# Loading x and the projection weights already transposed, instead of transposing them on TensorE

## The chip, the core and the metric

The kernel runs on one core of a Trainium2 chip. The metric is the device time of one execution in microseconds; the median of three executions before the change is 810.76. In the profile PE is TensorE (PEld its weight loads), ACT is ScalarE, DVE is VectorE, POOL is GpSimd, and SP is the engine that issues nearly all the DMAs.

## What is computed

One attention layer and one feed-forward layer with two routed experts, each followed by a residual sum and a normalisation. Cut to its core:

```python
# x [4, 1024, 256], 16 heads of 16, causal
qkv = x @ W_attn.T + b_attn                       # W_attn [768, 256]
att = softmax(mask(q @ k.T / sqrt(16) + rel_emb[bucket(i - j)]))
x   = layernorm(x + (att @ v) @ W_proj.T + b_proj)
e   = argmax(x @ gate_w.T)                        # 2 experts, hidden 1024
x   = layernorm(x + relu(x @ w1[e] + b1[e]) @ w2[e] + b2[e]
              + relu(x @ sw1 + sb1) @ sw2 + sb2)
```

## The kernel before

The change lies in the first stage, `project_in`, which computes q, k and v for all 4096 tokens in eight tiles of 512 tokens, numbered 0 to 7 (two to a batch, t = 0 and 1). Every fp32 product is made of three fp32r matmuls (`PRODUCTS`): each operand is split into a high part (rounded, by ACT) and a low part (the rest, by DVE).

For a tile, TensorE transposes the tile of x (`turn`, L648, eight 128x128 transposes into the PSUM tile `slots[:, 0]`), ACT copies the high part to `xt_hi` (L498, `high_x`), and DVE makes `xt_lo` (L548, `low_x`). TensorE then computes four groups of q and k channels, called c0 to c3 here, six matmuls each, into four PSUM banks (L708). ACT adds the bias and takes the high part (`parts`, L517) and squares it for a norm (L522), DVE takes the low part (L594), and SP stores both parts to `qk_d` in HBM, 512 KB for each group (L412, `store_tile`). Between c0 and c1 of a tile TensorE sums the squares of the tile ahead (`norms`, L658 and L660), for which POOL multiplies q by k (`selfs`, L476). After c3 come the transposes of the next tile, and then the 24 matmuls of v (`values`, L670), except in the last two tiles: there the v matmuls of tile 6 are made after tile 7's q and k.

The waits that matter: the `parts` buffer of a tile is that of the tile two before it, so ACT starts on c0 of tile n when all four stores of tile n-2 have landed (`act.wait_ge(stored[t], ...)`). In program order SP issues, for each tile n, the load of x for tile n+2 (L422), the four stores of tile n, and after tiles 1 to 4 two skewed loads of the position bias, `bias_t` (L406, 256 KB each, into 16 partitions). POOL masks the whole of `bias_t` (L483) when the last of those has landed, and then makes the two `selfs` of tile 6. SP loads the first attention unit (L252 and on) when the stores of tiles 0 to 5 have landed.

At the head, TensorE also transposes the eight 128-row blocks of the weights (L687) and the q and k biases (L678); the q and k channels are put from head-major into dimension-major order on the way by ACT (L503) and DVE (L557, L553). Attention (L1155, L1174) and the feed-forward stages follow; their only edited piece is the load of the bias of the hidden layer, `load_b1` (L1288), three DMAs of single floats issued by POOL.

Of the kernel before, what the change touches and what calls it, by code (L numbers as in the profile page):

```python
# [18 lines left out]
P = 128  # L19
# [3 lines left out]
E = 2  # L23
# [100 lines left out]
def build(nc, x, w_attn, b_attn, w_proj, b_proj, rel_emb, gate_w, w1, b1, w2, b2, sw1, sb1, sw2, sb2,  # L124
          buckets, out):
    with ExitStack() as ctx:
# [3 lines left out]
        def dram(name, shape, dt):  # L130
# [31 lines left out]
                          [sb1] + [b1[e] for e in range(E)], divide)  # L162
# [4 lines left out]
        with ExitStack() as held:  # L167
# [12 lines left out]
                               k_st, v_st, q_first, q_second, st_ld, x_tiles, w_attn, b_attn, w_proj, b_proj, rel_emb, buckets)  # L180
# [124 lines left out]
def project_in(nc, keep, ready, slots, o_ps, ident, wp_hi, wp_lo, bp_row, v_all, shared_at, y_at, bias_t, wide, neg_guard, guard_fill, qk_d, guard_d, pad_row, rs_at,  # L305
               k_st, v_st, q_first, q_second, st_ld, x_tiles, w_attn, b_attn, w_proj, b_proj, rel_emb, buckets):


    HG = H // KC
    with ExitStack() as ctx:  # L310
# [8 lines left out]
        stage_w = overlay(nc, "stage_w", [P, 8, C], F32, shared_at)  # L319
        qkb_row = sb("qkb_row", [2 * KC, P]); qkb_perm = sb("qkb_perm", [2 * KC, P])  # L320
# [3 lines left out]
        zeros = overlay(nc, "zeros", [P, B * GUARD * H * T // P], F32, shared_at + 2 * quarter)  # L324
        x_in = overlay(nc, "x_in", [P, TPB, NB, C], F32, shared_at + quarter)
# [13 lines left out]
        ld_w = [sem(f"ld_w{n}") for n in range(4)]  # L339
        ld_small = sem("ld_small"); ld_qkb = sem("ld_qkb"); pool_set = sem("pool_set"); ident_ok = sem("ident_ok")  # L340
        dist_ps = sem("dist_ps"); dist_sb = sem("dist_sb"); dist_out = sem("dist_out"); bias_in = sem("bias_in")
        bias_ok = ready.bias; perm_ok = sem("perm_ok"); qkb_ps = sem("qkb_ps"); qkb_ok = sem("qkb_ok")
        wt_ps = sem("wt_ps"); wt_hi = sem("wt_hi"); wt_lo = sem("wt_lo"); guard_out = sem("guard_out")
        x_ld = [sem("x_ld0"), sem("x_ld1")]
        xt_ps = sem("xt_ps"); xt_h = sem("xt_h"); xt_l = sem("xt_l"); qk_ps = sem("qk_ps")
# [16 lines left out]
        def order(ap, n):  # L362

            return ap.rearrange("p k (d h) -> p k d h", h=HG) if n < 4 else ap

# [3 lines left out]
        def w_place(n):  # L369

            bank = slots[:, 1 + n % 2, n // 2] if n < 4 else o_ps[:, n - 4] if n < 6 else slots[:, 0, n - 6]
            return bank[:, 0:2 * P]

        def as_kept(n):

            src = w_place(n).rearrange("p (k o) -> p k o", k=KC)
            return src.rearrange("p k (h d) -> p k d h", h=HG) if n < 4 else src

        def sync(sp):
            w_rows = w_attn.rearrange("(n p) c -> p n c", p=P)  # L380
# [7 lines left out]
            sp.dma_start(bv_row[:, :], b_attn[2 * C:3 * C].partition_broadcast(P)).then_inc(ld_small, 16)  # L388
            sp.dma_start(bp_row[:, :], b_proj.partition_broadcast(P)).then_inc(ld_small, 16)
            sp.dma_start(x_in[:, 1], x_tiles[:, 1]).then_inc(x_ld[1], 16)  # L390
            sp.wait_ge(pool_set, 1)
            sp.dma_start(guard_d.rearrange("b g h t -> (b g h t)").rearrange("(p n) -> p n", p=P), zeros[:, :]
                         ).then_inc(guard_out, 16)
# [22 lines left out]
            def body(b, before, after):  # L416
                for t in range(TPB):
                    n = TPB * b + t
                    if after:
                        nxt = at_tile(x_tiles, n + TPB)  # L420
# [72 lines left out]
        def scalar(act):  # L493
            def high_x(n, t, waits):
                act.wait_ge(xt_ps, n + 1)
                if waits:
                    act.wait_ge(v_ps, n - 1)
                nc.scalar.activation(xt[0][:, t], slots[:, 0], ACT.Copy).then_inc(xt_h, 1)  # L498

            high_x(0, 0, False)  # L500
            for n in range(8):
                act.wait_ge(wt_ps, n + 1)
                nc.scalar.activation(order(high_of(n), n), as_kept(n), ACT.Copy, scale=scale_of(n)).then_inc(wt_hi, 1)  # L503
            act.wait_ge(qkb_ok, 2)
# [29 lines left out]
        def vector(dve):  # L534
# [11 lines left out]
            def low_x(n, t):  # L546
                dve.wait_ge(xt_h, n + 1)
                dve.tensor_tensor(xt[1][:, t], slots[:, 0], xt[0][:, t].bitcast(F32), ALU.subtract).then_inc(xt_l, 1)  # L548

            def low_w(n):  # L550
                dve.wait_ge(wt_hi, n + 1)
                if n >= KC:
                    dve.tensor_tensor(order(low_of(n), n), as_kept(n), order(high_of(n), n).bitcast(F32), ALU.subtract  # L553
                                      ).then_inc(wt_lo, 1)
                    return
                for k in range(KC):
                    ins = dve.scalar_tensor_tensor(order(low_of(n), n)[:, k], as_kept(n)[:, k], scale_of(n),  # L557
# [1571 lines left out]
```

## Time and profile before

| | before |
|---|---|
| median of three runs | 810.76 us (809.89 to 816.84) |
| profiled execution, its own time | 810.34 us |
| its span in the trace | 808.6 us |
| first stage (start to the first attention matmul) | 99.44 us |
| PE busy, share of the span | 777.2 us, 96% |
| ACT, DVE, POOL busy | 541.2, 510.3, 240.9 us |

The span is the time between the first and last instruction in the trace; the profiled execution's own time is 1.74 us longer, and the median lies 0.42 us above it. The shares are means over stages with different limits, so the first stage has to be read by itself.

### The profile page before, as it was taken

The numbers are of one execution on the slowest core, as the hardware profiler recorded it, in microseconds if no ns is written. First come the engines' busy times: TensorE is split into PE (matmuls) and PEld (weight loads), VectorE is DVE, ScalarE is ACT, GpSimd is POOL, SyncE is SP. The second block draws the span as 40 slices with busy tenths as digits, with TensorE's granted clock in tenths as the row PEclk, the third lists the DMA queues.
The fourth block names the chain that finished last, engine by engine and source line by source line (L and its number), as shares of the span: only waits on it lengthen the run. The fifth ranks groups of instructions, "written<-read, shape, count | busy, mean of one in ns | idle before, by whom it ended". The sixth has DMA issues, their size and how long they took to land.

```text
span 808.6 us, 16215 instructions
## 1 busy us (share of the span) xinstructions
PE 777.2 (96%) x6153; PEld 567.4 (70%) x6153; DVE 510.3 (63%) x1118; ACT 541.2 (67%) x700; POOL 240.9 (30%) x200
## 2 busy tenths in 40 slices
PE   7998999999999999999899999999999999999993
PEld 6886644444444444445798989898999998899992
DVE  4666556667666666666967888976535444554553
ACT  5666499999999999996546555644444545455542
POOL 6224210000020021235154446342622323223332
PEclk9999989999999999999999999999999999999997
DMA  8899798775999798971762112110556343444300
GB/s 240 225 297 288 187 208 138 116 121 99 152 163 135 108 163 152 175 121 30 175 229 71 62 53 71 49 41 27 210 212 230 140 152 121 159 171 167 143 27 29
DMA packets 57927, 114.39 MB, mean 141 GB/s; under 512 B 8019, under 2 KB 35064, under 8 KB 55544
## 3 DMA queue, kind: packets, MB, share of 16 engines
q1 hardware_dynamic: 53048, 100.60, 52.9%
q0 software_dynamic: 4800, 12.73, 4.6%
q8 instruction: 50, 0.82, 0.5%
q14 instruction: 29, 0.24, 0.1%
HBM read 57.75 MB, written 32.49 MB: 112 GB/s over the span
## 4 chain that ended last, share of the span: by engine, by line
PE 84%; DVE 6%; ACT 4%; DMA 2%; issue 2%; SPq 0%; POOLq 0%; POOL 0%; ACTq 0%; DVEq 0%
PE slots L2041 20%; PE o_ps L1174 14%; PE slots L1155 13%; PE slots L2058 11%; PE o_ps L2058 10%; PE slots L708 6%; PE o_ps L670 2%; PE slots L1404 2%; ACT probs L1064 2%; DMA q_second<-guard_d 2%; DVE slots L1121 1%; DVE junk L1796 1%; PE slots L648 1%; PE slots L2023 1%; ACT probs L1066 1%
## 5 line engine op out<-in xcount | busy, mean ns | idle before, releaser
L1064 ACT ACTIVATE probs<-slots 128x1024 f32<-128x1024 f32 x270 | 254.2, 1032 | 2.2 <-DVE slots L1121 0.7
L1121 DVE TENSOR_TENSOR slots<-slots,bias_t 128x512 f32<-128x512 f32 (+1 forms) x288 | 163.5, 607 | 89.8 <-PE slots L1155 88.0
L1947 DVE TENSOR_TENSOR h_lo<-h_f,h_hi 128x512 fp32r<-128x512 f32 (+1 forms) x136 | 95.5, 704 | 105.5 <-PE o_ps L2058 70.0
L1174 PE MATMUL o_ps<-probs,v_st 128*32 128x384 f32 (+3 forms) x1920 | 154.8, 431 | 0.3 <-ACT probs L1064 0.3
L1765 ACT ACTIVATE h_f<-slots,b_cur 128x512 f32<-128x512 f32 (+1 forms) x72 | 47.8, 664 | 88.0 <-PE slots L2041 87.7
L1765 ACT ACTIVATE h_f<-slots,b_c 128x512 f32<-128x512 f32 x64 | 43.9, 686 | 65.8 <-PE slots L2041 63.8
L1769 ACT ACTIVATE h_hi<-h_f 128x512 fp32r<-128x512 f32 (+1 forms) x136 | 84.4, 620 | 4.3
L1155 PEld LDWEIGHTS slots<-q_first,k_st 50*128 50x128 f32 x480 | 38.4, 189 | 57.1 <-ACT probs L1064 37.2
L1174 PEld LDWEIGHTS o_ps<-probs,v_st 128*32 128x32 f32 x1920 | 46.5, 109 | 44.8 <-issue 27.8
L1155 PEld LDWEIGHTS slots<-q_second,k_st 50*128 50x128 f32 x480 | 37.4, 184 | 54.4 <-ACT probs L1064 42.1
L1155 PE MATMUL slots<-q_first,k_st 50*128 50x128 f32 (+3 forms) x480 | 69.8, 375 | 3.7 <-ACT probs L1066 1.6
L1155 PE MATMUL slots<-q_second,k_st 50*128 50x128 f32 (+3 forms) x480 | 68.6, 369 | 1.6 <-DMA q_second<-guard_d 0.8
L1720 POOL DMA_INDIRECT out<-o_out,id_i x32 | 35.6, 1113 | 102.5 <-DVE o_out L1911 95.2
L1003 POOL COPY v_st<-v_all 128x512 f32<-128x512 f32 x16 | 9.7, 619 | 161.8 <-PE o_ps L1174 161.8
L1682 POOL DMA_INDIRECT xs_d<-x,slot_i x32 | 35.8, 1118 | 74.0 <-DVE slot_i L1827 66.7
L1682 POOL DMA_INDIRECT base_d<-base,slot_i x32 | 40.7, 1273 | 46.3 <-DVE base L1889 38.7
L2041 PE MATMUL slots<-x1t_lo,cur_hi 128*128 128x512 f32 (+1 forms) x144 | 43.3, 382 | 0.0
L2041 PE MATMUL slots<-x1t_hi,cur_lo 128*128 128x512 f32 (+1 forms) x144 | 43.3, 382 | 0.0
L2041 PE MATMUL slots<-x1t_hi,cur_hi 128*128 128x512 f32 (+1 forms) x144 | 43.2, 381 | 0.0
L2041 PE MATMUL slots<-x1t_hi,shared_hi 128*128 128x512 f32 x128 | 40.5, 398 | 1.2 <-ACT x1t_hi L1334 1.2
L2058 PE MATMUL slots<-experts_hi,h_hi 128*128 x144 | 41.2, 286 | 0.2
L2058 PE MATMUL slots<-experts_hi,h_lo 128*128 x144 | 40.5, 281 | 0.0
(243 smaller groups left out, 1711.0 us busy)
## 6 DMA issues: line engine op xcount, KB each, us to landing
qk_d<-parts SPq DMA_DIRECT2D x32, 512.0 KB, 9.3
cur_hi<-experts_hi SPq DMA_DIRECT2D x9, 1024.0 KB, 4.8
cur_lo<-experts_lo SPq DMA_DIRECT2D x9, 1024.0 KB, 6.8
k_st<-qk_d SPq DMA_DIRECT2D x32, 256.0 KB
xs_sb<-xs_d SPq DMA_DIRECT2D x8, 528.0 KB, 4.7
x_in<-L_attn_x SPq DMA_DIRECT2D x8, 512.0 KB, 7.9
k_st<-qk_d SPq DMA_DIRECT2D x32, 128.0 KB
q_first<-qk_d SPq DMA_DIRECT2D x16, 256.0 KB
```

Of the source, the lines that this page charges most:

```text
L708: ins = pe.matmul(slots[:, 1 + c // 2, c % 2], wq[w][:, kc, P * c:P * c + P], xt[a][:, t, kc, :], start=(i == 0 and kc == 0), stop=(i == 2 ...
L1064: nc.scalar.activation(dst, src, ACT.Exp).then_inc(exped, 1)
L1121: ins = dve.tensor_tensor(tile, tile, bias_t[:, h0:h0 + 2, first:first + w], ALU.add)
L1155: ins = pe.matmul(slots[:, k % SLOTS, h, col:col + w], k_st[at:at + KROWS, buf, pair, P * j:P * j + P], q_st[buf][at:at + KROWS, pair, q0: ...
L1174: ins = pe.matmul(o_ps[32 * j2:32 * j2 + 2 * D, half, q:q + w], v_st[:, g, j, j2, :], probs[:, (k + j2 // 2) % PBUFS, j2 % 2, col:col + w] ...
L1682: pool.indirect_dma_start(rows[:, :], bass.IndirectOffsetOnAxis(slot_i[:, t % 2, k:k + 1], 0), src[:, k, :], None).then_inc(done, 16)
L1720: pool.indirect_dma_start(out_rows[:, :], bass.IndirectOffsetOnAxis(id_i[:, j % 2, k:k + 1], 0), (o_out if j < EXP_TILES - 1 else y2)[:, k ...
L1765: nc.scalar.activation(h_f[:, q % 2, 0:w], l1_bank[q % 2][:, 0:w], ACT.Relu, bias=bias).then_inc(hf_ok, 1)
L1769: nc.scalar.activation(h_hi[:, n % 3, 0:w], h_f[:, q % 2, 0:w], ACT.Copy).then_inc(hh_ok, 1)
L1947: dve.tensor_tensor(h_lo[:, n % 3, 0:w], h_f[:, q % 2, 0:w], h_hi[:, n % 3, 0:w].bitcast(F32), ALU.subtract).then_inc(hl_ok, 1)
L2041: ins = pe.matmul(l1_bank[q % 2][:, 0:P * blocks(u)], w1_of(u, w)[:, kc, P * q:P * q + P], (xt_hi, xt_lo)[a][:, kc, 0:P * blocks(u)], star ...
L2058: ins = pe.matmul(acc_bank[k], (h_hi, h_lo)[a][:, n % 3, P * k:P * k + P], w2_chunk(u, w, q, e), start=(q == 0 and i == 0), stop=(q == HC ...
```

## The change

The host hands over x as `x_cols` [128, 2, 4096] (channels on partitions), the weights as `w_cols` [256, 1024] with the q and k channels already in the order in which the kernel keeps them, the q and k biases as `qk_cols` [128, 4], and the hidden biases as `b1_cols` [128, 3, 8]. The kernel loads them straight into the layout of the matmuls, and ACT and DVE split them from SBUF. The zero fill of `guard_d` covers the one unit that is not overwritten later (32 KB instead of 512 KB). The original x is still read for the residual sum.

```diff
         def sync(sp):
-            sp.dma_start(x_in[:, 0], x_tiles[:, 0]).then_inc(x_ld[0], 16)
-            sp.dma_start(qkb_row[:, :], b_attn[0:2 * C].rearrange("(n p) -> n p", p=P)).then_inc(ld_qkb, 16)
-            for n in range(3):
-                sp.dma_start(stage_w[:, 2 * n:2 * n + 2, :], w_rows[:, 2 * n:2 * n + 2]).then_inc(ld_w[n], 16)
-            sp.dma_start(stage_w[:, 6:8, :], w_proj.rearrange("(n p) c -> p n c", p=P)).then_inc(ld_w[3], 16)
+            w_parts = w_cols.rearrange("(k p) o -> p k o", p=P)
+            sp.dma_start(x_in[:, 0], x_cols[:, :, 0:TT]).then_inc(x_ld[0], 16)
+            sp.dma_start(w_in[:, :, 0:2 * C], w_parts[:, :, 0:2 * C]).then_inc(ld_w[0], 16)
+            sp.dma_start(qk_bias[:, :], qk_cols).then_inc(ld_qkb, 16)
+            sp.dma_start(w_in[:, :, 2 * C:3 * C], w_parts[:, :, 2 * C:3 * C]).then_inc(ld_w[1], 16)
+            sp.dma_start(x_in[:, 1], x_cols[:, :, TT:2 * TT]).then_inc(x_ld[1], 16)
...
-                        sp.wait_ge(xt_ps, n + 1)
-                        sp.dma_start(x_in[:, t], nxt).then_inc(x_ld[t], 16)
+                        sp.wait_ge(xt_l, n + 1)
+                        sp.dma_start(x_in[:, t], x_cols[:, :, nxt:nxt + TT]).then_inc(x_ld[t], 16)
...
         def scalar(act):
             def high_x(n, t, waits):
-                act.wait_ge(xt_ps, n + 1)
+                act.wait_ge(x_ld[t], 16 * (n // TPB + 1))
                 if waits:
                     act.wait_ge(v_ps, n - 1)
-                nc.scalar.activation(xt[0][:, t], slots[:, 0], ACT.Copy).then_inc(xt_h, 1)
+                nc.scalar.activation(xt[0][:, t], x_in[:, t], ACT.Copy).then_inc(xt_h, 1)
...
             def low_x(n, t):
                 dve.wait_ge(xt_h, n + 1)
-                dve.tensor_tensor(xt[1][:, t], slots[:, 0], xt[0][:, t].bitcast(F32), ALU.subtract).then_inc(xt_l, 1)
+                dve.tensor_tensor(xt[1][:, t], x_in[:, t], xt[0][:, t].bitcast(F32), ALU.subtract).then_inc(xt_l, 1)
...
             dve.wait_ge(ld_qkb, 16)
-            dve.tensor_copy(qkb_perm[:, :].rearrange("n (d h) -> n d h", h=HG),
-                            qkb_row[:, :].rearrange("n (h d) -> n d h", h=HG)).then_inc(perm_ok, 1)
+            dve.tensor_scalar(qk_bias[:, 0:KC], qk_bias[:, 0:KC], float(D) ** -0.5, None, ALU.mult).then_inc(qkb_ok, 1)
             low_x(0, 0)
...
                     if n == 0:
-                        pe.wait_ge(wt_lo, 8)
-                    if t + 1 < TPB:
-                        turn.b = b
-                        turn(n + 1, t + 1)
-                    elif after:
-                        turn.b = b + 1
-                        turn(n + 1, 0)
+                        pe.wait_ge(wt_lo, 6)
...
     def load_b1(pool):
-        for i in range(M):
-            pool.dma_start(b1_c[:, i, :], b1_d[i].rearrange("(k p) -> p k", p=P),
-                         allow_slow_non_contiguous=True).then_inc(ld_b1, 16)
+        pool.dma_start(b1_c[:, :, :], b1_cols).then_inc(ld_b1, 16)
```

The order of the DMAs that SP issues at the head, before (each row a DMA, its destination and source, its shape and what it waits for):

```order
L381 DMA x_in<-L_attn_x 128x4x256
L382 DMA qkb_row<-L_attn_b_attn 4x128
L384 DMA stage_w<-L_attn_W_attn 128x2x256 x3
L385 DMA stage_w<-L_attn_W_proj 128x2x256
L386 DMA bkt<-buckets 32x384
L387 DMA rel<-L_attn_rel_emb 32x16
L388 DMA bv_row<-L_attn_b_attn 128x256
L389 DMA bp_row<-L_attn_b_proj 128x256
L390 DMA x_in<-L_attn_x 128x4x256
L392 DMA guard_d<-zeros 128x1024 [waits pool_set]
L422 DMA x_in<-L_attn_x 128x4x256 [waits xt_ps]
```

And now:

```order
L373 DMA x_in<-x_cols 128x2x512
L374 DMA w_in<-w_cols 128x2x512
L375 DMA qk_bias<-qk_cols 128x4
L376 DMA w_in<-w_cols 128x2x256
L377 DMA x_in<-x_cols 128x2x512
L378 DMA bkt<-buckets 32x384
L379 DMA rel<-L_attn_rel_emb 32x16
L380 DMA bv_row<-L_attn_b_attn 128x256
L381 DMA w_in<-w_cols 128x2x256
L382 DMA bp_row<-L_attn_b_proj 128x256
L384 DMA guard_d<-zeros 16x2x256 [waits pool_set]
L414 DMA x_in<-x_cols 128x2x512 [waits xt_l]
```

The bias of q and k, second before, is third and behind 1 MB instead of 512 KB; x of tile 1 moves from the ninth to the fifth place.

On TensorE, the end of tile 0 and the start of its v matmuls, before (`wt_lo` counts split weight blocks, `x_ld1` the loads of x):

```order
L708 MATMUL slots<-xt_hi,wq_hi 128x512 [waits wt_lo]
L708 MATMUL slots<-xt_hi,wq_hi 128x512
L708 MATMUL slots<-xt_hi,wq_lo 128x512 x2
L708 MATMUL slots<-xt_lo,wq_hi 128x512 x2
L648 MATMUL slots<-ident,x_in 128x128 [waits xt_l,x_ld1,wt_lo]
L648 MATMUL slots<-ident,x_in 128x128 x7
L670 MATMUL o_ps<-wq_hi,xt_hi 128x256 [waits dist_sb]
```

And now:

```order
L664 MATMUL slots<-xt_hi,wq_hi 128x512 [waits wt_lo]
L664 MATMUL slots<-xt_hi,wq_hi 128x512
L664 MATMUL slots<-xt_hi,wq_lo 128x512 x2
L664 MATMUL slots<-xt_lo,wq_hi 128x512 x2
L639 MATMUL o_ps<-wq_hi,xt_hi 128x256 [waits dist_sb,wt_lo]
```

The eight transposes are gone, and with them TensorE's wait for the load of x; it passes to ACT, here at the boundary of tiles 1 and 2, before (`parts_out0` counts the stores of the buffer for even tiles):

```order
L498 ACTIVATE xt_hi<-slots 128x1024 [waits v_ps,xt_ps]
L517 ACTIVATE parts<-slots,qk_bias 128x512 [waits qk_ps]
L522 ACTIVATE squares<-parts 128x512 [waits high_ok]
L517 ACTIVATE parts<-slots,qk_bias 128x512 [waits self_ok,parts_out0,qk_ps]
L522 ACTIVATE squares<-parts 128x512 [waits high_ok,norms_ready]
```

And now:

```order
L490 ACTIVATE xt_hi<-x_in 128x1024 [waits v_ps,x_ld0]
L509 ACTIVATE parts<-slots,qk_bias 128x512 [waits qk_ps]
L514 ACTIVATE squares<-parts 128x512 [waits high_ok]
L509 ACTIVATE parts<-slots,qk_bias 128x512 [waits self_ok,parts_out0,qk_ps]
L514 ACTIVATE squares<-parts 128x512 [waits high_ok,norms_ready]
```

Nothing is moved there; the first row waits for a DMA where it waited for TensorE.

## Rows read from the trace of the kernel before

**Rows 1.** Chain of work that ended last, first stage: start us, us, what.

```profile
10.33 2.85 PE slots L708 x12
...
17.78 2.84 PE o_ps L670 x24
20.62 1.40 PE slots L708 x6
...
26.94 0.87 PE slots L648 x8
...
77.01 0.89 PE slots L648 x8
77.92 1.03 ACT xt_hi L498
78.97 1.24 DVE xt_lo L548
80.25 2.47 PE slots L708 x6
...
88.36 2.82 PE o_ps L670 x24
```

**Rows 2.** Stretches: PE, PEld, DVE, ACT, POOL busy; granted clock; DMA share; GB/s.

```profile
30.00:32.50 2.50, 2.50 (x19) 1.53 (x17) 2.50 (x4) 0.56 (x2) 0.83 (x1) 1.00 0.34 125
32.50:35.00 2.50, 2.50 (x13) 2.04 (x12) 2.11 (x5) 1.66 (x4) 0.00 (x0) 1.00 1.00 313
...
60.00:80.00 20.00, 17.88 (x106) 13.98 (x104) 12.70 (x17) 12.36 (x19) 8.05 (x5) 1.00 1.10 289
80.00:82.70 2.70, 2.45 (x10) 1.51 (x12) 1.52 (x3) 0.18 (x1) 1.61 (x2) 0.65 0.19 66
```

**Rows 3.** DMAs issued about 3.3, 33.9, 61.5 and 63.1: size, us to landing.

```profile
stage_w<-L_attn_W_proj SPq DMA_DIRECT2D x1, 256.0 KB, 5.0
...
x_in<-L_attn_x SPq DMA_DIRECT2D x1, 512.0 KB, 7.9
...
qk_d<-parts SPq DMA_DIRECT2D x1, 512.0 KB, 9.6
...
x_in<-L_attn_x SPq DMA_DIRECT2D x1, 512.0 KB, 13.2
```

**Rows 4.** Timeline of SP's queue: start us, us, instruction.

```profile
3.28 0.47 SPq L385 DMA_DIRECT2D stage_w<-L_attn_W_proj  x1
...
33.93 0.52 SPq L422 DMA_DIRECT2D x_in<-L_attn_x  x1
...
63.11 1.37 SPq L422 DMA_DIRECT2D x_in<-L_attn_x  x1
...
81.38 0.34 SPq L252 DMA_DIRECT2D k_st<-qk_d  x1
```

**Rows 5.** Timeline of ACT and POOL, tiles 1 and 6; in brackets idle before, releaser.

```profile
27.85 1.03 ACT L498 ACTIVATE xt_hi<-slots 128x1024 fp32r<-128x1024 f32 x1 [0.92 <-PE slots L648]
...
75.41 3.71 POOL L483 TENSOR_SCALAR_AFFINE_SELECT bias_t<-bias_t 128x4096 f32<-128x4096 f32 x1 [4.52 <-DMA bias_t<-bias_rows]
79.10 2.51 POOL L476 TENSOR_TENSOR selfs<-parts 128x512 bf16<-128x512 f32 x2
```

**Rows 6.** Timeline of the head: PE, ACT and DVE.

```profile
5.08 1.94 PE L648 MATMUL slots<-ident,x_in 128*128 128x128 f32 x8 [5.08 <-DMA x_in<-L_attn_x]
...
7.97 1.56 ACT L503 ACTIVATE wq_hi<-slots 128x256 fp32r<-128x256 f32 x4
...
9.51 0.88 DVE L557 SCALAR_TENSOR_TENSOR wq_lo<-slots,wq_hi 128x128 fp32r<-128x128 f32 x4
```

**Rows 7.** The page's groups of instructions: two that read SBUF alone.

```profile
L1947 DVE TENSOR_TENSOR h_lo<-h_f,h_hi 128x512 fp32r<-128x512 f32 (+1 forms) x136 | 95.5, 704 | 105.5 <-PE o_ps L2058 70.0
...
L1769 ACT ACTIVATE h_hi<-h_f 128x512 fp32r<-128x512 f32 (+1 forms) x136 | 84.4, 620 | 4.3
```

**Rows 8.** Waits up to 140 us: us in total, times, longest.

```profile
PEld o_ps L1174 <- POOL v_st L1003: 0.2, 1, 0.2
```

More of the change, by code:

```diff
@@ L121, in bucket_rows, with build @@
     return rows
-def build(nc, x, w_attn, b_attn, w_proj, b_proj, rel_emb, gate_w, w1, b1, w2, b2, sw1, sb1, sw2, sb2,
-          buckets, out):
+def build(nc, x, b_attn, b_proj, rel_emb, gate_w, w1, w2, b2, sw1, sw2, sb2, buckets, x_cols, w_cols, qk_cols, b1_cols, out):
     with ExitStack() as ctx:
@@ L161, in build @@
         tile = tile_steps(nc, ctx, slots, o_ps, ident, y_t, wp_hi, wp_lo, bp_row, work_at, TILE_BYTES, x_tiles,
-                          [sb1] + [b1[e] for e in range(E)], divide)
+                          b1_cols, divide)
         shared_w = (overlay(nc, "shared_hi", [P, 2, KC * HID], F32R, shared_at),
@@ L638, in tensor @@
         def tensor(pe):
-            def turn(n, t):
-                pe.wait_ge(x_ld[t], 16 * (n // TPB + 1) if isinstance(n, int) else 16 * (turn.b + 1))
-                if not (isinstance(n, int) and n == 0):
-                    pe.wait_ge(xt_l, n)
-                if not (isinstance(n, int) and n <= 1):
-                    pe.wait_ge(normed, 2 * (n - 1))
-                for kc in range(KC):
-                    for k in range(NB):
-                        ins = pe.transpose(slots[:, 0, kc, P * k:P * k + P], x_in[:, t, k, P * kc:P * kc + P], ident[:, :])
-                ins.then_inc(xt_ps, 1)
             def norms(n):
@@ L675, in tensor @@
             pe.wait_ge(ident_ok, 1)
-            turn(0, 0)
-            pe.wait_ge(perm_ok, 1)
-            pe.transpose(o_ps[:, 1, 0:2 * KC], qkb_perm[:, :], ident[0:2 * KC, 0:2 * KC]).then_inc(qkb_ps, 1)
-            for n in range(8):
-                if n % 2 == 0:
-                    pe.wait_ge(ld_w[n // 2], 16)
-                if n == 5:
-                    pe.wait_ge(qkb_ok, 1)
-                if n == 6:
-                    pe.wait_ge(xt_l, 1)
-                for kc in range(KC):
-                    ins = pe.transpose(w_place(n)[:, P * kc:P * kc + P], stage_w[:, n, P * kc:P * kc + P], ident[:, :])
-                ins.then_inc(wt_ps, 1)
             pe.wait_ge(member_ok, 2)
@@ L696, in body @@
                         if n == 0:
[L697 removed]
+                            pe.wait_ge(wt_lo, c + 1)
                             if c == 2:
@@ L1708, in gpsimd @@
         pool.wait_ge(route_ok, 2)
-        pool.wait_ge(tile.ld_b1, 16 * M)
+        pool.wait_ge(tile.ld_b1, 16)
         expert = [pool.value_load(expert_i[0:1, j:j + 1], min_val=0, max_val=1) for j in range(2)]
@@ L1744, in scalar @@
     def scalar(act):
-        act.wait_ge(tile.ld_b1, 16 * M)
+        act.wait_ge(tile.ld_b1, 16)
         def root2(j):
@@ L2107, in at_tile, with by_dimension, laid_out @@
     return dram[:, bass.ds(t, 1)].rearrange("p n k c -> p (n k) c")
-_INS = ['L0_attn_x', 'L0_attn_W_attn', 'L0_attn_b_attn', 'L0_attn_W_proj', 'L0_attn_b_proj', 'L0_attn_rel_emb',
-        'L0_ffn_gate_w', 'L0_ffn_w1', 'L0_ffn_b1', 'L0_ffn_w2', 'L0_ffn_b2', 'L0_ffn_sw1', 'L0_ffn_sb1',
-        'L0_ffn_sw2', 'L0_ffn_sb2']
+_INS = ['L0_attn_x', 'L0_attn_b_attn', 'L0_attn_b_proj', 'L0_attn_rel_emb', 'L0_ffn_gate_w', 'L0_ffn_w1', 'L0_ffn_w2',
+        'L0_ffn_b2', 'L0_ffn_sw1', 'L0_ffn_sw2', 'L0_ffn_sb2']
+def by_dimension(a):
+    return a.reshape(2 * KC, H // KC, D, -1).transpose(0, 2, 1, 3).reshape(2 * C, -1)
+def laid_out(inputs):
+    w, b = inputs['L0_attn_W_attn'], inputs['L0_attn_b_attn']
+    b1 = np.concatenate([inputs['L0_ffn_sb1'][None], inputs['L0_ffn_b1']])
+    return {
+        "x_cols": inputs['L0_attn_x'].reshape(B * T, KC, P).transpose(2, 1, 0),
+        "w_cols": np.concatenate([by_dimension(w[:2 * C]), w[2 * C:], inputs['L0_attn_W_proj']]).T,
+        "qk_cols": by_dimension(b[:2 * C, None]).reshape(2 * KC, P).T,
+        "b1_cols": b1.reshape(M, HC, P).transpose(2, 0, 1),
+    }
 def kernel(**inputs):
```

71 lines of the change are left out of this document (27 added, 44 removed).

## The prediction, written before the changed kernel was run

> **What bounds the kernel now.** I read the chain of waits first, in the first stage, since nearly all of the diff lies there. TensorE alone carries it from the first matmul to tile 7: 17.78 to 26.94 to 77.01, tile after tile with no piece of another engine [rows 1]. The repeating part is c0 to c3 in 6.32 us (20.62 to 26.94), eight transposes in 0.87, and the v matmuls in 2.84, about 10.0 a tile. Only before tile 7 does the chain leave TensorE: transposes, ACT 1.03, DVE 1.24, then c0 at 80.25 [rows 1]. This invites the sum "seven transposes of 0.87 go".
>
> The second view is the DMA share by stretch, and it warns against that sum. At 30 to 32.5 us the DMA engines are 0.34 busy, from 32.5 on 1.00, and 1.10 over 60 to 80, at 289 GB/s [rows 2]. The queue also grows: x of tile 4, issued at 33.93, lands 7.9 us later (41.8); x of tile 7, issued at 63.11, takes 13.2 (76.3) [rows 3, 4]. So three tiles of DMA work take 34.5 us, 11.5 each, while TensorE needs 10.0. TensorE has lived on an empty queue at the start, and at the end nothing of that is left: x of tile 7 lands 0.7 us before its transposes at 77.01. The last store of tile 4, issued about 61.5, lands 9.6 later, at 71.1 [rows 3]; ACT may start on c0 of tile 6 only then, and TensorE ends it at 77.01 - 6.32 + 1.40 = 72.1 [rows 1]. POOL's mask of `bias_t` starts when the last bias load has landed, 75.41, and its two products for the norms of tile 6 end at 81.6 [rows 5]; c0 of tile 7 ends at 82.7. Three paths from the DMA queue stand within about 1 us of TensorE. Taking work from TensorE alone moves the bound to the queue.
>
> **The head.** By 4.94 us x has landed (TensorE starts at 5.08 [rows 6]); the last of the four weight loads, 1 MB further on, is issued at 3.28 and lands 5.0 later, at 8.3 [rows 3, 4], so 1 MB takes about 3.3 us. The first weight load is now 512 KB and lands at about 6.6, the q and k bias behind it at about 6.8, and DVE's first product is now queued behind it. DVE: 0.2 for the scale, 1.24 for `xt_lo` [rows 1], to 8.2, then one weight block, 0.44 as twice 0.88 / 4 [rows 6]: TensorE starts c0 at about 8.65. ACT's weight blocks at 0.39 [rows 6] keep ahead. Before, c0 started about 10.33. That is 1.7 us.
>
> But TensorE now starts cold. Its first eight transposes took 1.94 us, against 0.87 later [rows 6, 1]: half pace, paid until now by work that is removed. The nearest row for what a cold start costs the q and k groups is tile 7, where TensorE had waited and the granted clock was 0.65 [rows 2], between its levels of 1.2 and 2.4 GHz: 80.25 to 88.36 is 8.11 us for what takes 6.32 elsewhere, 1.8 more [rows 1]. So the v matmuls of tile 0 start at 8.65 + (17.78 - 0.87 - 10.33 = 6.6) + 1.8 = 17.05, plus the ~0.2 between pieces, against 17.78: gain 0.5. The bounds are 0 and 2.3 (no cold cost).
>
> The chain shows c0 at full pace right behind the transposes (twelve matmuls in 2.85, twice 1.40 [rows 1]). The Trainium skill (TensorE: Matmul & The Clock Gate, Part 4: PE-mode transpose) says that transposes do not count as busy for the clock; by that, the start would have been cold before as well and the head would gain 2.3. This trace disagrees, since nothing but transposes ran ahead of 10.3 us.
>
> **The tiles.** Without `turn` TensorE needs 9.13 a tile, so if nothing else held it c0 of tile n would come 0.5 + 0.87 (n - 1) earlier, 4.85 for tile 6. The DMA work does not shrink with it: the same 512 KB stores and bias loads, and the same bytes of x, in 2 KB pieces instead of 1 KB. No row prices x by piece; 512 KB at the 289 GB/s of [rows 2] is 1.8 us, and each 0.1 us off or on counts four times (tiles 4 to 7). I take it as unchanged. The smaller zero fill frees 480 KB long before 30 us, where the queue has room, so I give it nothing.
>
> What does move the queue is when its saturated stretch begins: at the last stores of tile 1 and the bias loads behind them. Those wait for DVE's c2 and c3, behind `xt_lo`, behind `xt_hi`, which stood idle 0.92 us for TensorE's transposes [rows 5]. Now it starts once c2 is squared. So the stretch begins 0.5 + 0.92 = 1.4 us earlier, and its landings with it.
>
> Then at tile 7: (a) x lands at 74.9; ACT 1.03, DVE 1.24 and three hand-overs of 0.05: c0 at 77.3 instead of 80.25, ending at 79.8; (b) bias lands at 74.0, POOL is done at 80.2, and the norms of tile 6, which stand between c0 and c1, start at 80.2 instead of about 82.7: **2.5 us**, the later of the two; (c) the stores of tile 5 land at 81.38 - 1.4 = 80.0 [rows 4], 0.2 behind c0, which only delays ACT. In tile 6, ACT waits for the stores of tile 4 (69.7) about 2.4 us longer than TensorE's c0 (67.3), but its three evictions and squares are done by 73.8, ahead of x. The cold stretch starts 3 us earlier and norms only 2.5, so about 0.3 of its 1.8 falls off the path.
>
> ACT and DVE read x and weights from SBUF instead of PSUM. Nearest rows: 620 and 704 ns for 512 elements [rows 7], against 1030 and 1240 for 1024: nothing dearer than now, at most 0.1 each cheaper. I take nothing.
>
> **Behind the stage.** One load of `b1` instead of three frees POOL, whose v copy held TensorE 0.2 us once [rows 8]: gain 0 to 0.2, I take 0.2. All else is the same program, shifted.
>
> **Sum.** 2.5 + 0.3 + 0.2 = 3.0 us off the profiled execution's 810.34 is 807.3; the median was 0.42 above it: **807.8**. With the bounds of the head (0 and 2.3 instead of 0.5) it is 808.3 and 806.0.
>
> **Rivals.** *TensorE stays the bound* (the queue catches up, 2 KB pieces being cheap enough: x of tile 7 must land by 72.2, 2.7 us earlier than in my sum, 0.7 for each of four loads). c3 of tile 6 ends at 77.01 - 4.85 = 72.15, c0 of tile 7 starts at 74.55, gain 5.7, and 0.2: 804.9, or 803.1 with no cold cost. For: loads are the part of the queue that changes shape. Against: share 1.10 and bytes unchanged.
>
> *Nothing reaches the end*: the queue's stretch begins when it did, because DVE or the bias load holds tile 1 as before, so norms of tile 6 stay at 82.7: 0.2 to 1 us, 809.8 to 810.6. For: three paths end together there.
>
> *The loads of x become slow, and the kernel slower.* A tile of `x_cols` is 256 pieces of 2 KB with 16 KB between them in HBM, where it was one contiguous 512 KB. If such a load takes twice 1.8 us, x of tile 7 lands 7.2 later than in (a), at 82.1, and c0 starts at 84.5, 4.3 late: 815. It decides from 0.7 us more a load (2.5 instead of 1.8, about 210 GB/s). Against: the queue's stores also write 2 KB pieces with gaps. The Trainium skill (DMA: Bandwidth & Descriptors, Latency and other measured facts) reports such slow copies for large power-of-two row pitches, 207 GB/s at 512 KiB. No run here shows it yet, and the pitch here is smaller.
>
> That the change does not do what it says is no rival: the transposes are gone from TensorE's order.
>
> **How the numbers follow.** Queue-bound with a small gain (806.0 to 809.5) 0.62; TensorE-bound (803.1 to 804.9) 0.16; nothing reaches the end (to 811.3, as runs scatter) 0.13; slow loads (about 815) 0.07; other 0.02. The range 803.0 to 811.3 holds the first three. Over 1% (about what a measurement of this kernel can tell) is below 802.7 or above 818.9: faster 0.04, mostly the second case with a warm head, slower 0.03, same 0.93.
>
> **What would show it.** In the profile after: first L664 near 8.65 at half pace; a tile's period near 9.1 in tiles 1 to 5; landing times of x growing faster than 7.9 to 13.2; ACT idle in tile 6 for a DMA of `qk_d`; TensorE idle some 5 us (72.2 to 77.3) before tile 7, released by x; norms of tile 6 released by POOL. Wrong would be no idle before tile 7 beyond 2.4 us, or x landing in 8 us throughout.

## The result, and the profile after

| | before | after |
|---|---|---|
| median, 20 runs each | 810.73 us (809.39 to 817.12) | 819.49 us (813.52 to 825.2) |
| ratio, 95% interval | | 1.0081 (1.0061 to 1.0102) |
| profiled execution, its span | 810.34, 808.6 us | 820.22, 818.5 us |
| first stage, to the first attention matmul | 99.44 us | 101.92 us |

The changed kernel is slower, by 8.8 us between the medians; the forecast was 807.8 (803.0 to 811.3). The ratio follows the means; that of the medians is larger (1.0108), since eight of the 20 executions of the kernel before lie above 813 us and twelve below 811.

The chain of waits after, first stage (start us, us, what), to be laid beside [rows 1]:

```profile
2.20 5.08 DMA qk_bias<-qk_cols
...
9.23 4.33 PE slots L664 x12
...
17.30 2.83 PE o_ps L639 x24
20.13 1.39 PE slots L664 x6
...
29.27 1.39 PE slots L664 x6
...
60.31 15.49 DMA x_in<-x_cols
75.82 1.06 ACT xt_hi L490
76.91 1.36 DVE xt_lo L540
...
78.31 2.93 PE slots L664 x6
81.24 0.55 PE slots L627 x4
81.79 0.42 PE slots L629 x2
82.21 5.13 PE slots L664 x18
87.34 2.82 PE o_ps L639 x24
...
97.45 0.18 ACT neg_guard L520
97.63 4.29 issue
101.92 0.81 PE slots L1105 x2
```

Up to 97.45 this is the forecast with other sizes: the v matmuls of tile 0 at 17.30 (17.78 before), a tile every 9.14 us, then a gap of 6.1 us ahead of tile 7, which a DMA ends. "Issue" is time in which the engine waits for nothing that the profile shows. The chain of before ends the stage with 0.79 of it:

```profile
98.47 0.18 ACT neg_guard L528
98.65 0.79 issue
99.44 0.52 PE slots L1155 x2
```

Here the same place takes 4.29. 1.0 us gained by 97.45 (the chain of before has `neg_guard` at 98.47) is 2.5 lost by 101.92.

The same kernel, stretches (PE, PEld, DVE, ACT, POOL busy; granted clock; DMA share; GB/s); the first answers to [rows 2]:

```profile
60.00:80.00 20.00, 13.88 (x72) 10.86 (x71) 10.42 (x13) 10.90 (x16) 9.59 (x5) 0.92 0.99 285
...
97.45:101.92 4.47, 0.00 (x0) 0.03 (x1) 0.00 (x0) 1.09 (x2) 3.67 (x7) 0.88 0.37 108
100.80:111.10 10.30, 7.91 (x36) 3.51 (x40) 4.07 (x8) 6.43 (x7) 0.64 (x2) 0.50 0.96 161
225.00:245.00 20.00, 16.85 (x180) 7.58 (x176) 11.04 (x20) 17.23 (x19) 5.13 (x2) 0.98 1.05 141
```

Behind the idle stretch attention runs at 1.2 GHz for 10.2 us (granted clock 0.50); before, it was 6.8 (101.3 to 108.1). The last row holds a second loss. Its place in the list of waits (235 to 262 us; us in total, times, longest) and in the chain:

```profile
PE slots L1105 <- DMA q_first<-guard_d: 3.1, 1, 3.1
```

```profile
227.71 16.51 DMA q_first<-guard_d
```

TensorE stood 3.06 us (241.2 to 244.26) for a unit of q and k, and ran at half clock until 251.0. Set against the kernel before instruction by instruction, ACT is 1.0 us early at 97 us, 2.8 late at 111, 7.6 late at 257 and 9.9 late at the end; the cause of the last 2.3 us is open.

### The profile page after: what moved, and what is told of

Read it like the earlier page. It is cut to its first block, busy times and chain, and to the rows that moved or that the text cites. A ratio compares the mean times of both kernels' runs of the same rounds, so it can differ in the third digit from the quotient of the medians.

```text
span 818.5 us, 16039 instructions
## 1 busy us (share of the span) xinstructions
PE 773.4 (94%) x6072; PEld 561.4 (69%) x6072; DVE 510.7 (62%) x1114; ACT 541.2 (66%) x700; POOL 241.2 (29%) x198
## 4 chain that ended last, share of the span: by engine, by line
PE 81%; DVE 6%; DMA 5%; ACT 4%; issue 2%; SPq 1%; POOLq 0%; POOL 0%; ACTq 0%; DVEq 0%
PE slots L1989 20%; PE o_ps L1124 15%; PE slots L1105 13%; PE slots L2006 11%; PE o_ps L2006 10%; PE slots L664 5%; PE slots L1352 2%; ACT probs L1014 2%; DMA q_first<-guard_d 2%; DMA x_in<-x_cols 2%; PE o_ps L639 2%; DVE slots L1071 1%; DVE h_lo L1895 1%; PE slots L1971 1%; ACT probs L1016 1%
## 5 line engine op out<-in xcount | busy, mean ns | idle before, releaser
L1895 DVE TENSOR_TENSOR h_lo<-h_f,h_hi 128x512 fp32r<-128x512 f32 (+1 forms) x136 | 98.9, 729 | 106.3 <-PE o_ps L2006 69.6
L1124 PE MATMUL o_ps<-probs,v_st 128*32 128x384 f32 (+3 forms) x1920 | 156.6, 436 | 0.3 <-ACT probs L1014 0.3
L1989 PE MATMUL slots<-x1t_lo,shared_hi 128*128 128x512 f32 x128 | 40.6, 399 | 0.0
```

Source lines behind the costliest of these rows:

```text
L1124: ins = pe.matmul(o_ps[32 * j2:32 * j2 + 2 * D, half, q:q + w], v_st[:, g, j, j2, :], probs[:, (k + j2 // 2) % PBUFS, j2 % 2, col:col + w] ...
L1895: dve.tensor_tensor(h_lo[:, n % 3, 0:w], h_f[:, q % 2, 0:w], h_hi[:, n % 3, 0:w].bitcast(F32), ALU.subtract).then_inc(hl_ok, 1)
L1989: ins = pe.matmul(l1_bank[q % 2][:, 0:P * blocks(u)], w1_of(u, w)[:, kc, P * q:P * q + P], (xt_hi, xt_lo)[a][:, kc, 0:P * blocks(u)], star ...
```

## The experiments

The kernel before, measured beside the runs, has a median of 810.56 us for the first eight, and of 811.12, 811.57 and 811.50 for the next four, three and two. The first four ask whether the 4.29 us hang on the number of instructions that TensorE has issued.

**Padding.** The runs add idle instructions, waits on a semaphore that is long set. The edit, at the head of TensorE's program (169 in the first run, 85 in the third; 87 in the kernel before for the second); each pair of waits becomes one instruction:

```diff
+            for _ in range(2 * 169):
+                pe.wait_ge(pool_set, 1)
             pe.wait_ge(ident_ok, 1)
```

> The changed kernel with 169 more instructions on TensorE's queue ahead of its first matmul: waits on a semaphore that is long set, so that they do nothing. It gives TensorE as many instructions ahead of the branch that ends the first stage (the test for exact_maxima) as the kernel before has there (1088; the changed one has 919). Theory A, instruction fetch: the branch stalls TensorE 3.86 us in the changed kernel (0.35 before) because the block of 256 instructions in which it lands had not been fetched; with the count restored it is 0.2 to 0.5 us again, the first attention matmul comes near 98.4 instead of 101.92, and the kernel is 3 to 4 us faster than the changed one, about 815 to 816 where that is 819.5. Rival B, the stall comes with the new loads or with the clock at that point, not with the count: the branch still takes 3.5 to 4.1 us and the time stays 819 to 820. Of the second loss (TensorE waiting 3.06 us at 241 us for q_first, and a half-clock stretch behind it): theory C, it depends on how the DMA loads fall in time and may go or stay with a shift of 3.5 us; if it goes as well, the time is 810 to 811.

> The kernel before with 87 more idle instructions on TensorE's queue ahead of its first matmul, so that the branch stands at the same place in its block of 256 instructions as in the changed kernel (1088 + 87 = 1175 = 919 + 256). Nothing of the change is in it. Theory A (instruction fetch): the branch takes 3.5 to 4.1 us instead of 0.35, attention starts 3.5 us later, and the time is 814 to 815 (3.5 to 4 over the kernel before), more if a later wait at about 241 us opens as it did in the changed kernel. Rival B (the new loads or the clock cause the stall): the branch takes 0.35 us and the time is 810.5 to 811.

> The changed kernel with 85 more idle instructions on TensorE, halfway to the count of the kernel before (919 + 85 = 1004). Theory A: the branch is cheap or dear by where it and its target stand against a block's boundary, so it is either 0.2 to 0.5 or 3.5 to 4.1 us, nothing between; 1004 lies just under a multiple of 256 (1024) and the target beyond it, so I expect the next block to have been fetched by then only if the fetch runs ahead of the boundary, which the fetch times will show. Rival B: 3.5 to 4.1 us, as in the changed kernel. Rival D, each added instruction delays TensorE in itself: a time above the changed kernel's by 1 us or more.

Measured: 823.68 (818.67 to 831.28), 825.85 (819.56 to 827.83) and 811.31 us (809.02 to 822.56). The chains at the branch, of the first:

```profile
108.93 0.18 ACT neg_guard L520
109.11 0.82 issue
109.93 0.52 PE slots L1107 x2
```

and of the kernel before with 87 more:

```profile
104.58 0.18 ACT neg_guard L528
104.76 3.80 issue
108.57 0.81 PE slots L1157 x2
```

The stall left the changed kernel and appeared in the kernel before, which holds nothing of the change: theory A holds, rival B falls. The times hide it in the first two, because I had priced the idle instructions at nothing. They follow each other at about 109 ns, so that the first matmul of the first run came at 19.62 us instead of 9.23, and its first stage ended at 109.93 where 98.4 was expected. The third run shows it in the time: 8 us less than the changed kernel. TensorE's compare-and-branch in the traces (in us), with the place where it stands:

```
kernel                   TensorE instructions   since the last     branch
                         ahead of the branch    16 KB fetch        us
before                   1088                   138                0.35
after                     919                   200                3.86
after, 169 at the head   1088                   138                0.35
before, 87 at the head   1175                   187                3.34
after, 85 at the head    1004                    42                0.45
after, shorter body       919                   200                0.35
```

The branch jumps over the body of `exact_maxima`, some 350 instructions that do not run here. The instruction queue moves 16 KB at a time, 50 times in the span for 12,468 TensorE instructions, one fetch per 249. In the changed kernel the fetch ahead of the branch is at 73.58 us and the next at 99.37, behind the branch's start at 97.90; in the kernel before there is one at 88.04. The middle column fits a limit, which is an inference: 42, 138 and 350 more are under two blocks of 249, where 187 and 200 and 350 more are beyond them, and with the shorter body 200 and some 220 are under them again. (The column is good to some 25: the fetch is now and then earlier or later against the instructions, and a second trace of the first program has 162.)

The Trainium skill (Advanced Engine Details and Errata, ISA Cache) gives lines of 16 KB, 256 instructions, and only two of them. The trace agrees with the first, with one fetch per 249; the number of lines was not measured. The Trainium skill (the same page, Control Flow Timing) has about 108 ns for a compare-and-branch; here it is 350 at best and 3,860 at worst.

**The v matmuls of tile 6 in the idle time.** With the 169 instructions, and:

```diff
-                    if not after:
+                    if not after and t:
                         continue
```

(And the later call of `values` for tile 6, with its wait, is removed.)

> The changed kernel with the 169 idle instructions and with the 24 v matmuls of tile 6 made ahead of tile 7's q and k groups instead of behind them. TensorE stood idle 6.12 us there (72.19 to 78.31), waiting for x of tile 7, and then ran 6.8 us at half clock. The 24 matmuls take 2.84 us at full clock. Theory: they fit in the idle time whole, so the stage ends 2.84 us earlier than in the run with the padding alone; if TensorE then starts tile 7 with a warmer clock it is up to 1.8 more. Against the run with the padding alone: 2 to 4.5 us faster, 811 to 813 (or 806 to 808 if the wait at 241 is gone in both). Rival: what ends the stage is the DMA queue and POOL's norms of tile 6 at about 82.2, and ACT's evictions; then the gain is under 1 us.

Measured: 826.2 us (822.7 to 830.54) against 823.68: no gain. The 2.5 us more lie within the scatter of six executions each; in the profiled ones the stage ends at 112.69 instead of 109.93. The rival holds. The timeline of TensorE (in brackets the idle time before and its releaser):

```profile
89.14 1.22 PE L666 MATMUL slots<-xt_hi,wq_hi 128*128 128x512 f32 x2 [3.12 <-DVE xt_lo L540]
...
100.49 0.40 PE L627 MATMUL slots<-squares,member 128*32 128x512 bf16 x4 [2.22 <-POOL selfs L468]
```

The matmuls that were moved had covered the wait for tile 7's norms; it opened to 2.22 us, and TensorE then ran at half clock from 101.7 to 122.1.

**The two losses apart.** The 85 instructions put between tiles 6 and 7 (first run), and the 1 MB load of the shared expert's weights put a batch earlier (second in the changed kernel, third in the kernel before, fourth with the 85):

```diff
+                    if n == TILES - 1:
+                        for _ in range(2 * 85):
+                            pe.wait_ge(pool_set, 1)
                     pe.wait_ge(xt_l, n + 1)
...
-                if 1 <= b <= 2:
-                    load_shared(b - 1)
+                if b in (0, 2):
+                    load_shared(b // 2)
```

> The changed kernel with the same 85 idle instructions, but placed on TensorE between the end of tile 6 and the start of tile 7, where it stood idle 6.12 us for x. In the run with 85 at the head they took the branch's stall away (98.78 to 99.88 is 1.10 us, against 4.51) but each took about 65 ns ahead of the first matmul. Theory A (fetch): the branch is short again, and the head's delay is gone too, since 85 x 0.065 = 5.5 us fit in the 6.12; attention starts at about 98.5 and the time is 808 to 809, which is what the forecast had without the stall. Rival B: the 8 us came from somewhere else in that run (from the head), then this one stays at 815 to 820.

> The changed kernel with the first 1 MB load of the shared expert's weights one batch earlier (b = 0 instead of 1), where the DMA engines have room (share 0.8 instead of 1.03); all else as in the changed kernel, the stall at the branch included. Theory C: TensorE's wait for an attention unit at 241 to 268 us, 3 to 5 us in most runs with the half-clock stretch behind it, comes from that load, queued in the same 17 us as a unit of attention; without it the kernel loses the branch's 3.5 to 4 only: 814 to 815 in all its runs, with a spread under 3 us. Rival E, the wait comes from the rsum and unit loads alone: 819 with the same spread as the changed kernel (813.5 to 825).

> The kernel before with the same move of the first 1 MB load. 14 of its 37 runs so far lie at 813 to 819 and the others at 809 to 811. Theory C: the upper group is the wait for q_second at 255 us (0.83 us in the profiled run) opening to 3 to 5 us, and it vanishes: all runs at 808.5 to 811, median 809.5 to 810.5. Rival E: two groups as before.

> Both edits on the changed kernel: 85 idle instructions in TensorE's idle time before tile 7, and the first 1 MB load one batch earlier. If both theories hold: 807.5 to 808.5, with few runs above 811, and 2 to 3 us under the kernel before. If only the fetch theory holds: 808 to 809 with a group at 815. If the two losses are of one kind and the branch only started the second: no better than the run with the 85 alone.

Measured: 812.01 (809.98 to 818.07), 814.25 (812.43 to 815.45), 809.85 (808.78 to 811.04) and 810.66 us (809.26 to 812.59). Theories A and C hold: the branch takes 0.45 and 0.35 us with the 85, and with the load early none of the three traces has the second wait. The scatter of the kernel before (45 of its 130 executions beside the experiments are above 812.4 us) shrinks to 2.3 us. The load is issued at 228.01 us, right behind the unit of attention that lands at 244.22, and its own landing took 22.3 us in the changed kernel; the issues of 225 to 235 us there (KB each, median us to landing):

```profile
shared_raw<-L_ffn_sw SPq DMA_DIRECT2D x1, 1024.0 KB, 22.3
...
y_t<-o_sb SPq DMA_DIRECT2D x4, 64.0 KB, 17.5
```

The two runs with the 85 instructions came out 2 to 3 us above what was expected. c0 of tile 7 started at 79.29 and 79.79, not 78.31, which is 1.0 to 1.5 of it. The chain of the first shows that the instructions themselves took only 0.24 of that (they ran beside the last matmuls of tile 6 and the wait for x); `xt_lo` took 2.75 where the profiled run of the changed kernel has 1.36:

```profile
76.30 2.75 DVE xt_lo L540
79.05 0.24 issue
79.29 2.90 PE slots L667 x6
```

The last experiment comes back to this. The rest is open.

**No stall without padding.** TensorE's body of `exact_maxima` gets a loop over two groups of heads, which shortens the jump by about 128 instructions; nothing that is executed changes. All four runs have the early load too. Second run: 22 matmuls of no use in the idle time before tile 7. Third: SP's and POOL's order. Fourth: both (14 matmuls).

```diff
-                        for h in range(HG):
...
+                        with pe.Fori(0, HG // UH) as u:
+                            pe.wait_ge(all_ld, 16 * PARTS_DMAS * (2 * (KC * b + c) + u + 1))
+                            for h in range(UH):
...
+                    if n == TILES - 1:
+                        pe.wait_ge(v_ev, TILES - 2)
+                        for _ in range(22):
+                            pe.matmul(o_ps[:, 0, 0:TT], wq[0][:, 0, 0:P], xt[0][:, 0, 0, :], start=True, stop=True)
...
                         sp.dma_start(x_in[:, t], x_cols[:, :, nxt:nxt + TT]).then_inc(x_ld[t], 16)
+                    if 2 <= n <= P // SKEW // 2 + 1:
+                        skew_bias((2 * n - 4, 2 * n - 3))
                     if n < TILES - 1:
                         store_tile(b, t)
-                    if 1 <= n <= P // SKEW // 2:
-                        skew_bias((2 * n - 2, 2 * n - 1))
...
                         pool.tensor_tensor(selfs[:, c], parts[:, t, c, 0].bitcast(F32),
                                            parts[:, t, KC + c, 0].bitcast(F32), ALU.mult).then_inc(self_ok, 1)
+                    if n == TILES - 2:
+                        pool.wait_ge(bias_in, 16 * P // SKEW)
+                        pool.affine_select(out=bias_t[:, :, :], in_=bias_t[:, :, :], compare_op=ALU.is_ge, fill=MASKED,
+                                           base=0, pattern=[[0, H], [1, WIN]], channel_multiplier=-1).then_inc(bias_ok, 1)
...
```

(The mask is taken out where it stood, behind the loop over the batches.)

> The changed kernel with the first 1 MB load early (as in the run at 814.25) and with TensorE's body of exact_maxima, which is jumped over here, written with a loop over two groups of four heads instead of eight heads in a row: 128 instructions less between the branch and its target, nothing different that is executed. From the traces the branch is short where it stands 42, 110 or 138 instructions into its block of 256 and long at 187 and 200: a target some 350 instructions on then lies in the next block, fetched already, or in the one behind it. With the distance cut to about 220 the target is in the next block wherever the branch stands. Theory A: the branch takes 0.35 to 0.45 us instead of 3.86 with no idle instruction added; 814.25 - 3.5 = 810.7, or 809.5 if the half-clock stretch at the start of attention is 6.8 us and not 10.2. Rival: the stall is the taken branch itself in some cases, then 814.

> As the run before it in this list, with 22 matmuls of no use (512 columns, 0.233 us each, 5.1 us) on TensorE in its idle time before tile 7. In the changed kernel TensorE idled 6.12 us there and ran 6.8 us at half clock: c0 to the v matmuls of tile 6 took 8.87 us, against 6.32 for the same work at full clock. Theory F: that cold stretch is why the first stage gave 1.0 us and not 2.8; with TensorE busy tile 7 takes 6.4 to 6.6 us and the stage ends 2.2 us earlier, 1.5 to 2.5 us off the run without them (808 to 809). Rival G: POOL's norms of tile 6 (POOL ends at 80.6) hold c1 anyway, as c0 at full pace would end at 79.7, and ACT's evictions come next: gain under 1 us.

> As the first run of this list, with SP's loads of the position bias put behind the next tile's load of x, and POOL's mask of it behind the two products of tile 6. Theory H, the DMA queue sets the end of the stage: x of tile 7 lands about 1.8 us earlier (74.0 instead of 75.8), POOL's products for tile 6 end at about 76 instead of 80.6, c0 of tile 7 starts at 76.5, and the stage ends 1.8 us earlier or a little more: 808 to 809. Rival: the queue's backlog only changes its order, the stores of tiles 4 and 5 land later and hold ACT: no gain, 810.5.

> Both of the last two (14 matmuls of no use instead of 22, since x comes earlier). If F and H both hold: tile 7 starts at 76.5 and runs at full clock, the stage ends about 4 us earlier than in the first run of this list, 806 to 807.5. If only one holds, 808 to 809.

Measured: 810.06 (807.11 to 811.54), 808.89 (807.09 to 810.93), 805.33 (803.68 to 808.11) and 803.82 us (802.42 to 805.71), the last at 0.9886 of the kernel before (0.9843 to 0.9929). The first settles the stall: 4.2 us below the same kernel with the long body (the ratios to the kernel before are 0.9972 and 1.0031), with as many instructions ahead of the branch. The second gained 1.2, with executions that scatter over 3.8: mostly the rival, since POOL held the norms,

```profile
81.45 0.40 PE L627 MATMUL slots<-squares,member 128*32 128x512 bf16 x4 [0.81 <-POOL selfs L468]
```

The third gained 4.7 where 1.8 was expected. Its profiled execution starts attention at 94.56 us. The first run's does so at 96.93, but that is its fastest execution, at 807.11 us; the same program with the load left in its place, below, has 99.40 at 810.26, and 4.8 us between the two fits the medians. In the fourth the chain no longer leaves TensorE ahead of tile 7 (L653 are the 14 matmuls):

```profile
73.51 3.28 PE o_ps L653 x14
76.79 1.40 PE slots L668 x6
```

Its attention starts at 94.21 us, 0.35 ahead of the third's; most of the 1.5 us between the two medians (of six and ten executions) the traces do not show.

**What is the change's own?** The kernel before with the early load and the shorter body (first), with SP's and POOL's new order too (second), and the changed kernel with the shorter body alone (third):

> The kernel before with the early 1 MB load and the shorter body of exact_maxima. Its branch was short already. Theory A: nothing changes, 809.5 to 810.3 (809.85 without the shorter body); against it, the changed kernel with the same two edits, at 810.06, shows what the change itself is worth without stall and without the second wait. If the time moves by more than 0.8 us, other places of the program depend on where the blocks of 256 instructions fall too.

> As the run before, with SP's and POOL's order as in the run at 805.33 (bias loads behind the next x, mask behind the two products of tile 6). In the kernel before, TensorE is busy up to tile 7 and idles 2.37 us there for the eight transposes' way through ACT and DVE, which the reorder leaves. Theory H': the reorder gives the kernel before at most 0.5 to 1 us (norms of tile 6 no longer held by POOL at 82.7), 809 to 809.5, and most of the 4.7 us that it gave the changed kernel is the change's own gain, held back by the queue. Rival: it gives the kernel before 3 us or more, 806 to 807; then the change is worth little even so.

> The changed kernel with the shorter body alone; the 1 MB load is where it was. Theory A: no stall, 810 in the runs without the second wait, and a group 4 to 5 us higher. If the stall itself brought the second wait about (attention 3.5 us late), the higher group is as seldom as in the kernel before (2 in 5) or more so, and the median is 810 to 812; if the change brings it about, over half of the runs lie at 813 to 817.

Measured: 810.99 (810.2 to 813.73), 810.79 (808.72 to 813.35) and 811.07 us (807.78 to 813.17). The reorder gives the kernel before 0.2 us and the changed one 4.7: with it the change is worth 5.5 us (805.33 against 810.79), without it 1 us at most. The profiled execution of the second, its slowest at 813.35, has a wait of 1.93 us for a unit of attention at 137.91, which no other trace has; its cause is open. And with the stall gone but the load left in its place, none of 12 runs is above 813.2 (three are above 813.0); in the two kernels with 85 idle instructions and no stall 5 of 25 are, while 16 of 20 runs of the changed kernel lie above 816, where its own run with the early load ends at 815.5. So the stall brought most of the second loss as well: taking out the stall gives 8.4 us, the early load alone 5.2, both 9.4. Why a start 3.5 us later makes that wait more frequent is not settled; the kernel before has such runs in one case of three without a stall.

**The reorder's halves.**

> As the run at 810.06 (early load, shorter body), with POOL's mask of the bias behind its two products of tile 6; SP's order as in the changed kernel. Theory K, contention between DVE and POOL: DVE's xt_lo of tile 7 takes 1.24 to 1.5 us (only a product of 1.3 to 1.8 us can stand beside it) instead of 2.8; c0 of tile 7 starts at x's landing + 2.4 instead of + 4.0, 1.5 us earlier, and POOL's products end at about 76 instead of 80: 808 to 808.5. Theory H, the queue: x lands as late as before and nothing else was in the way: 809.5 to 810.5.

> As the run at 810.06, with SP's bias loads behind the next tile's x; POOL's order as in the changed kernel. Theory H: x of tile 7 lands at about 72 to 73 and c0 starts about 75.5, but the mask starts later (its last load lands 2 us later) and POOL's products of tile 6, behind it, end at about 82, so that the norms hold TensorE: no gain or a loss, 810 to 811.5. Theory K adds that xt_lo, if it runs ahead of the mask, takes 1.24 us. If the SP order is all that counts, 805.5 to 807.

Measured: 810.27 (807.08 to 811.6) and 809.44 us (806.57 to 812.24): neither half shows in the median beside 810.06. The timelines show what each does. ACT, DVE and POOL in the run at 810.06, where neither order is changed:

```profile
72.88 3.71 POOL L475 TENSOR_SCALAR_AFFINE_SELECT bias_t<-bias_t 128x4096 f32<-128x4096 f32 x1 [5.95 <-DMA bias_t<-bias_rows]
73.78 1.06 ACT L490 ACTIVATE xt_hi<-x_in 128x1024 fp32r<-128x1024 f32 x1 [0.76 <-DMA x_in<-x_cols]
74.86 2.80 DVE L540 TENSOR_TENSOR xt_lo<-x_in,xt_hi 128x1024 fp32r<-128x1024 f32 x1 [2.97 <-ACT xt_hi L490]
```

and ACT and DVE with POOL's order alone changed:

```profile
74.27 1.06 ACT L490 ACTIVATE xt_hi<-x_in 128x1024 fp32r<-128x1024 f32 x1 [0.86 <-DMA x_in<-x_cols]
75.36 1.23 DVE L540 TENSOR_TENSOR xt_lo<-x_in,xt_hi 128x1024 fp32r<-128x1024 f32 x1 [3.06 <-ACT xt_hi L490]
```

`xt_lo` starts behind POOL's mask, takes 2.80 us and ends 1.1 us after it; without the mask it takes 1.23. With SP's order alone x is there by 73.1, but `xt_lo` starts behind the mask and takes 2.41 us. Only both together bring c0 of tile 7 to 75.31. The contention is shown (in all 14 traces of the changed kernel and its variants, this `xt_lo` ends 1.08 us after the mask in the eleven where it starts behind it, and takes 1.23 us in the three where it doesn't); that it and the queue add up to 4.7 us is argued from these starts, and the median of the POOL half, where c0 started 1.1 us earlier in the profiled run, does not show its part.

## Why the prediction was wrong

The step that failed is "All else is the same program, shifted". Removing 169 instructions from TensorE's queue moved the branch against the 16 KB blocks of its instruction stream, and its target was no longer among those fetched: 4.2 us at once (814.25 against 810.06), and through the second wait 5.2 more (819.49 against 814.25). The three medians were taken apart; beside them the kernel before lies at 810.73, 810.56 and 811.12. I looked for what the transposes cost on TensorE and in the DMA queue, and nowhere at what follows the stage. The range and the 0.03 for "slower" had no place for it, nor for a second wait, which already showed as 0.83 us in the kernel before (`q_second`, 255.36 to 256.19):

```profile
PE slots L1155 <- DMA q_second<-guard_d: 0.8, 1, 0.8
```

Step by step:
- *The head, 0.5:* right in the sum, by two misses that partly cancel. v of tile 0 started at 17.30 (17.05 and 0.2 in the sum, 17.78 before). The 24 cold matmuls took 1.5 more than before, not 1.8. c0 started at 9.23, not 8.65. The bias landed at 7.28, not 6.8, but that is not all of it: DVE's scale of it, priced at 0.2, ended at 8.95, just behind POOL's fill of `k_st`, and so did `xt_lo`:

```profile
1.86 7.06 POOL L455 MEMSET k_st<- 32x4096 f32 x2
...
7.30 1.65 DVE L548 TENSOR_SCALAR qk_bias<-qk_bias 128x2 f32<-128x2 f32 x1 [5.09 <-DMA qk_bias<-qk_cols]
7.38 1.57 DVE L540 TENSOR_TENSOR xt_lo<-x_in,xt_hi 128x1024 fp32r<-128x1024 f32 x1
```

  In the 14 traces of the changed kernel and its variants the scale starts between 6.71 and 8.00 and always ends at 8.94 or 8.95; in the run at 808.89 it starts at 6.85, and c0 stands at 9.23 all the same. That the fill holds it is argued from this; no run leaves the fill out.
- *A tile in 9.13:* right, 9.14.
- *x of tile 7 at 74.9:* the profiled run of the changed kernel has 75.8; the later ones in the same order have 73.8 to 75.0, or 75.2 to 76.4 with the 85 idle instructions. Slow x loads, the rival, did not come: the page's median for them is 6.9 us, before it was 7.9.
- *2.5 + 0.3 for the stage:* mis-sized, 1.0 measured. c0 came at 78.31, not 77.3; c0 to the v matmuls took 9.0 us, where the sum had 7.8, because after 6.1 us idle TensorE ran 6.8 us at half clock (3.4 before). POOL's norms were ready at 80.6 as forecast (80.2), but c0 itself, at half clock, ended only at 81.24.
- *"ACT and DVE read x from SBUF instead of PSUM ... nothing dearer than now":* wrong beside POOL, as the last experiment shows. The group that I took for it already held the warning, behind its mean of 704 ns [rows 7]: two of its 136 instructions took over 2.1 us, behind an elementwise instruction of POOL.

```profile
609.47 2.39 POOL L1738 TENSOR_TENSOR bs_sb<-bs_sb,other_row 128x1024 f32<-128x1024 f32 x1 [5.90 <-DMA bs_sb<-base_d]
...
610.26 2.16 DVE L1947 TENSOR_TENSOR h_lo<-h_f,h_hi 128x512 fp32r<-128x512 f32 x1 [2.11 <-PE o_ps L2058]
613.06 2.33 DVE L1947 TENSOR_TENSOR h_lo<-h_f,h_hi 128x512 fp32r<-128x512 f32 x1 [0.65 <-PE o_ps L2058]
```
- *TensorE-bound, 804.9:* it was the right end of the range for a queue that lets x through, 805.33 with SP's and POOL's order changed, and attention starting at 94.56 instead of the 99.90 of the kernel before with the early load and the shorter body.

## What to carry to other kernels

After an edit that removes or adds instructions on an engine, look at its taken branches and the "issue" time around them: a jump over a long body cost from 0.35 to 3.9 us by where it stood, and a shorter body (a loop in the path that isn't taken) ended that in all nine traces that have it, while padding costs about 109 ns an instruction, hidden only where the engine waits anyway. Where a row's price is a group's mean, look at the longest of the group and at what stood beside it. Taking work from an engine that shares the bound with a DMA queue gives little until the queue's order lets the next input through; here 0 to 1 us alone and 5.5 with the order changed. Where a kernel's runs fall in two groups, look for a wait of under 1 us on a load that shares its stretch with a large one.

## Of the hardware, not expected

- A taken branch on TensorE took 0.35 to 0.45 us or 3.34 to 3.86 us, and nothing between, in 19 traces, by its place in the instruction stream.
- A DVE instruction with two SBUF inputs (`xt_lo`, 128x1024) took 1.23 us where it started first, also with a product of POOL starting beside it, and 2.41 to 2.85 where it started behind POOL's `affine_select` over 128x4096. POOL's product of 128x512 took 1.76 where it started behind `xt_lo` and 1.30 alone: the later of the two pays. It is held back and not slowed: `xt_lo` ended 1.08 us after the mask in all 11 traces in which it had started behind it. With x in PSUM (before, and its variants) `xt_lo` and the product kept their pace, `xt_lo` also beside the last 0.41 us of the mask. The Trainium skill (GPSIMD Engine Reference, 1. Specifications) says that the two engines contend when DVE has two SBUF inputs; the runs agree and give these sizes.
- TensorE's idle instructions, waits that are long satisfied, followed each other at 109 ns in the mean, in five traces with 85 or 169 of them.
